# The own rows of two graph layers in four buffers, and the next load ahead of the store

## The edit

`xt` and its semaphores `loaded` become four instead of three, in all three layers. A load waits for the users of the group four back instead of three back. SP issues the load of group 0 first, and then in turn k the load of group k + 1, ahead of the store of group k - 3 (k - 5 in layer 2).

```diff
-        xt = [sb(f"xt{h}", [P, W, D]) for h in range(3)]
+        xt = [sb(f"xt{h}", [P, W, D]) for h in range(4)]
...
-        loaded = [sem(f"loaded{h}") for h in range(3)]
+        loaded = [sem(f"loaded{h}") for h in range(4)]
...
             def load(k):
-                if k >= 3:
-                    sp.wait_ge(y_ps, k - 2)
-                    sp.wait_ge(pre_ready, k - 2)
-                sp.dma_start(xt[k % 3][:, :, :], group8(T[old], k)).then_inc(loaded[k % 3], 16)
+                if k >= 4:
+                    sp.wait_ge(y_ps, k - 3)
+                    sp.wait_ge(pre_ready, k - 3)
+                sp.dma_start(xt[k % 4][:, :, :], group8(T[old], k)).then_inc(loaded[k % 4], 16)
...
             lag = 5 if decode else 3
+            load(0)
             for k in range(G + lag):
-                if k < G:
-                    load(k)
+                if k + 1 < G:
+                    load(k + 1)
                 if decode and 3 <= k < G + 3:
                     load_x(k - 3)
                 if k >= lag:
                     store(k - lag)
```

More of the change, by code:

```diff
@@ L2707, in gather_sum @@
                 pe.wait_ge(diag_ready, k + 1)
-                pe.wait_ge(loaded[k % 3], 16 * (k // 3) + 16)
+                pe.wait_ge(loaded[k % 4], 16 * (k // 4) + 16)
                 for s in range(W):
-                    last = t.matmul(y[:, s * P:(s + 1) * P], xt[k % 3][:, s, :], diag[h][:, s, :], start=False, stop=s % 4 == 3, skip_group_check=True)
+                    last = t.matmul(y[:, s * P:(s + 1) * P], xt[k % 4][:, s, :], diag[h][:, s, :], start=False, stop=s % 4 == 3, skip_group_check=True)
                 last.then_inc(y_ps, 1)
@@ L2840, in statistics @@
                 dve.wait_ge(o_ps, k + 1)
-                dve.wait_ge(loaded[k % 3], 16 * (k // 3) + 16)
+                dve.wait_ge(loaded[k % 4], 16 * (k // 4) + 16)
                 if k >= 2:
                     dve.wait_ge(norm_ready, k - 1)
-                v.tensor_tensor(pre[h][:, :, :], psO[k % nps][:, :, :], xt[k % 3][:, :, :], ALU.add).then_inc(pre_ready, 1)
+                v.tensor_tensor(pre[h][:, :, :], psO[k % nps][:, :, :], xt[k % 4][:, :, :], ALU.add).then_inc(pre_ready, 1)
                 dve.wait_ge(pre_ready, k + 1)
```

## What the kernel has to compute

```python
x = jax.nn.relu(X @ W_enc0 + b_enc0)
x = x @ W_enc1 + b_enc1
for _ in range(msg_steps):                      # 3
    h = x @ W_conv
    msg = h[row] * norm[:, None]                # edges, and a loop at every node
    agg = jax.ops.segment_sum(msg, col, num_segments=n) + b_conv
    x = _layer_norm(x + agg, ln_g, ln_b)
x = jax.nn.relu(x @ W_dec0 + b_dec0)
x = x @ W_dec1 + b_dec1
```

## Where the time went without the edit

| | before |
|---|---|
| time, median of 3 (lowest to highest) | 6306.14 us (6299.54 to 6309.47) |
| the profiled execution: its time, its span | 6306.09 us, 6304.3 us |
| busy over the span: PE, DVE, POOL, ACT | 4516.2, 3821.0, 2931.8, 2719.0 us |
| from the first to the last store, layer 0 | 3301.4 to 4204.3 us |
| from the first to the last store, layer 1 | 4246.6 to 5157.1 us |
| loads of `xt`, median from issue to landing, from `scratch_xa`, `scratch_xb` | 4.3, 5.2 us |

### Its profile

The page is one execution under the profiler, slowest core; times in us unless marked ns, Lnnn a source line. Parts: engine busy times, 40 slices in busy tenths (PEclk is TensorE's granted clock), DMA queues, the critical chain, the costliest instruction groups (busy, mean ns, idle before and its releaser), DMA issues. The chain is left out here.

```text
span 6304.3 us, 81309 instructions
## 1 busy us (share of the span) xinstructions
PE 4516.2 (72%) x27295; PEld 3660.8 (58%) x27295; DVE 3821.0 (61%) x10691; ACT 2719.0 (43%) x5869; POOL 2931.8 (47%) x3036
## 2 busy tenths in 40 slices
PE   0542267666766668867777777867778869999996
PEld 0431144444444448857766666656666658888884
DVE  4999533333333335632238888878888876666663
ACT  0011011111111113334447777767767756676663
POOL 1000477776777630100026666656666655555551
PEclk9999855555555556689998898988988889999997
DMA  3001911111111112223335545545544543333331
GB/s 73 1 1 26 92 11 10 10 10 10 11 10 10 10 29 61 85 83 113 117 113 158 152 153 155 156 128 158 153 152 152 152 131 99 100 100 97 100 100 38
DMA packets 439419, 523.52 MB, mean 83 GB/s; under 512 B 201897, under 2 KB 334611, under 8 KB 438803
## 3 DMA queue, kind: packets, MB, share of 16 engines
q1 hardware_dynamic: 331219, 374.11, 19.6%
q0 software_dynamic: 94976, 133.29, 10.9%
q10 hardware_dynamic: 12768, 10.44, 0.5%
HBM read 332.02 MB, written 193.16 MB: 83 GB/s over the span
## 5 line engine op out<-in xcount | busy, mean ns | idle before, releaser
L2692 POOL DMA_INDIRECT l_row<-scratch_xa,fast_rho_i x1176 | 1142.4, 971 | 1402.4 <-POOLq L133 622.6
L2788 ACT ACTIVATE l_norm<-l_pre,l_mean 128x128 f32<-128x128 f32 x2352 | 937.3, 481 | 139.1 <-DVE l_mean L2860 139.1
L2706 PE MATMUL l_psY<-l_hot,l_row 128*128 128x171 f32 (+1 forms) x3528 | 637.6, 335 | 239.3 <-DVE l_hot L2833 161.5
L2710 PE MATMUL l_psY<-l_diag,l_xt 128*128 128x128 f32 x4704 | 659.8, 300 | 207.3 <-DMA l_xt<-scratch_xa 105.9
L2710 PEld LDWEIGHTS l_psY<-l_diag,l_xt 128*128 128x128 f32 x4704 | 624.8, 212 | 242.6 <-issue 230.6
L2706 PEld LDWEIGHTS l_psY<-l_hot,l_row 128*128 128x128 f32 x3528 | 585.3, 209 | 303.5 <-DVE l_hot L2833 178.3
L2692 POOL DMA_INDIRECT l_row<-scratch_xb,fast_rho_i x588 | 585.4, 996 | 368.0 <-issue 163.5
L2721 PE MATMUL l_psO<-k_w_conv,l_yT 128*128 128x128 f32 x4704 | 698.4, 293 | 0.0
L2120 POOL DMA_INDIRECT g_row<-scratch_rows,fast_src_i x588 | 555.0, 944 | 292.4 <-issue 152.7
L2721 PEld LDWEIGHTS l_psO<-k_w_conv,l_yT 128*128 128x128 f32 x4704 | 586.2, 196 | 142.2 <-issue 142.2
L2844 DVE TENSOR_TENSOR l_pre<-l_psO,l_xt 128x1024 f32<-128x1024 f32 x294 | 358.8, 1220 | 477.0 <-PE l_psO L2721 476.9
(11 more groups left out here) (308 smaller groups left out, 7705.0 us busy)
## 6 DMA issues: line engine op xcount, KB each, us to landing
l_xt<-scratch_xa SPq DMA_DIRECT2D x196, 512.0 KB, 4.3
scratch_xa<-f_xo SPq DMA_DIRECT2D x98, 512.0 KB
scratch_xb<-l_xo SPq DMA_DIRECT2D x98, 512.0 KB
l_xt<-scratch_xb SPq DMA_DIRECT2D x98, 512.0 KB, 5.2
scratch_xa<-l_xo SPq DMA_DIRECT2D x98, 512.0 KB
l_row<-scratch_xa,fast_rho_i POOLq DMA_INDIRECT x1176
scratch_rows<-q_row ACTq DMA_DIRECT2D x14, 728.0 KB, 6.0
j_row<-scratch_rows SPq DMA_DIRECT2D x14, 728.0 KB, 7.5
```

The source lines that it names most:

```text
L2692: pool.indirect_dma_start(row[h][:, b, :], None, T[old][:, :], bass.IndirectOffsetOnAxis(ap=F["rho_i"][:, s:s + 1], axis=0)).then_inc(rows ...
L2706: t.matmul(y[:, CUT[b]:CUT[b + 1]], row[k % 3][:, b, :], hot[h][:, b, 0:wide_of(b)], start=b % 3 == 0, stop=False, skip_group_check=True)
L2710: last = t.matmul(y[:, s * P:(s + 1) * P], xt[k % 3][:, s, :], diag[h][:, s, :], start=False, stop=s % 4 == 3, skip_group_check=True)
L2788: last = nc.scalar.activation(norm[h][:, s, :], pre[h][:, s, :], ACT.Identity, bias=mn[:, 1, s:s + 1], scale=mn[:, 5, s:s + 1])
```

## Timing with the edit

The kernel now needs 3.1% less time.

The changed kernel takes 6109.44 us at the median of five executions (6105.34 to 6122.06), beside 6309.47 us for the kernel before (6299.54 to 6316.76): a ratio of 0.969, with a 95% interval from 0.9672 to 0.9709. It is faster. The profiled execution took 6109.44 us, its span is 6107.6 us.

The account below looks back on a forecast made before the run. The prediction took DVE to set the pace in layers 0 and 1, in a loop over PE and SP. Removing 174.7 us of DVE's waits would give 6131 us; keeping back some 17 us gave 6148 us, range 6122 to 6210 us.

Parts of the forecast that it names:

- The cause: Layers 0 and 1: own-row loads issue only behind a finished group's store; the change issues them about 8.49 us sooner.
- DVE's waits: Layers 0 and 1: DVE's waiting for the product can come off, 83.2 and 91.5 us, together 174.7 us.
- The step that failed: Layers 0 and 1: 174.7 us of DVE's waits off gives 6131 us; some 17 us kept back, so 6148 us.
- The part kept back: Layers 0 and 1: some 17 us not counted as gain, since slower matmuls (3.75 us) may still make DVE wait.
- Layer 2, the third message step: Layer 2 keeps its time: PE is busy for all 980 us, so an earlier load shortens nothing.
- The feared collision: All three layers: loads collide with neighbour-row gathers, 0.3 us at each of 98 groups per layer, about 6394 us; slower 0.04.

## Review

### Why the prediction was right in direction and wrong in size

**The cause was named, and the runs bear it out.** The forecast was that SP's loads of the nodes' own rows come too late, that TensorE's (PE's) sums and with them VectorE (DVE) are held up, and that an earlier load takes DVE's waits off. In the kernel before, SyncE (SP) issued each load of own rows behind a store that waits for the end of DVE's gain and bias. The load then landed after PE wanted it, PE's sums came late, and at about every second group of 1024 nodes DVE stood idle in front of its addition: 174.7 us in layers 0 and 1, the first two of the three message steps, together. With the load issued a turn earlier that wait is 1.6 us, and the two layers take 1629.0 us in place of 1813.4 us, 184.4 us less. With the new order and the old three buffers the layers also take 814.3 and 814.6 us, and the kernel is as fast within what was measured: beside the kernel before on one chip, the whole change has a ratio of 0.9718 and the order alone 0.9734, with overlapping intervals. With four buffers and the old order the kernel takes as long as before (1.0014 of it, 1.0 to 1.0027). So the main cause is the place of the load in SP's program; the fourth buffer moves no time that was measured.

The Trainium skill has a rule that bears on this. By "DMA: Bandwidth & Descriptors", section "Anatomy of one DMA — SWDGE (gpsimd) path", DMA engines do not wait on semaphores; a wait for one is made by the sequencer that issues, before it hands the transfer over. The section is on transfers that GpSimd issues, and SP's loads here agree with it: with three buffers in the new order the load left 2.90 us after one store and 5.57 us ahead of the next, when its own condition was met; in the old order it left 0.42 us behind the store, at 4408.61, though the addition that frees its buffer had ended 6.07 us before (4401.31 + 1.23 = 4402.54).

**The step that failed is the sum, in three terms.** The forecast took the 174.7 us of DVE's waits and kept 17 us of it back, for a gain of 158 us; the profiled spans differ by 196.7 us.

1. The part kept back. It was meant for stretches of slow matmuls that would go on holding DVE, read from matmuls that took 3.75 us on one group. They came with the late load and were no condition of their own: with the order changed, the same matmuls take 2.05 us, the granted clock in these layers is 0.99 in place of 0.88 to 0.89, and DVE's wait is 1.6 us. PE's waits did not go away, but got shorter: the longest is 1.6 us in place of 3.1 us. Nearly all of DVE's waits came off, 173.1 us.
2. What the waits do not count. DVE's busy time, for the same instructions, fell from 763.43 to 757.31 us in layer 0 and from 762.55 to 757.43 us in layer 1, 11.2 us together. Most of it is overlap: an addition that need not wait begins at 4512.81, while the one-hots ahead of it end at 4511.09 + 1.80 = 4512.89, and one that waits begins after them. In the traces of the two layers 87 additions begin 0.08 us ahead of that end before the change and 186 after it; 99 times 0.08 us is 7.9 us. The rest was not traced to a cause. With the 11.2 us, 173.1 + 11.2 = 184.3 us, and the layers lost 184.4 us.
3. A stage that the change does not touch. 11.7 us of the difference lie ahead of layer 0, where the nodes' stage took 320.2 us after and 332.2 us before. When both kernels ran again it was 333.8 us with the change and 320.8 us without: chance, and it happened to fall on the favourable side of this comparison.

The range's lower end, 6122 us, left room for 184 us, about what the layers gave. Without the third term the profiled execution would have stood at some 6121 us, at the very edge: that it lies 13 us below the range, and not 1 us, is luck. The old kernel's own time counts too: in two later sets of runs it took 6280.12 and 6289.30 us in place of 6309.47 us, and the whole change gained 176.2 us beside the latter (6113.13 us). What makes the old kernel differ so was not found; its layers 0 and 1 took 1806.9 us in a trace of the later runs, in place of 1813.4 us, and its nodes' stage was the short one.

**Layer 2, the third message step, was read rightly.** PE is busy for all 980 us of a stretch of that layer both before and after, and the time from the last store of layer 1 to the end is 1147.2 us before and 1146.6 us after.

**The feared collision did not come.** The forecast's way to a slower time was that loads moved forward would hold up the gathers of the neighbours' rows on GpSimd (POOL). Between the first and the last store of layers 0 and 1 PE nowhere waits for gathered rows, though the DMA rate there rose from 153 and 151 GB/s to 168 GB/s, and layer 2 kept its time.

**What paces the layers now.** DVE, as far as the runs show. It is busy for 757 of 814 us, and PE waits for its one-hots (115.6 us in layer 0) and nowhere for gathered rows. With the bias addition left out of the changed kernel, 1.22 us a group, the layers took 765.4 and 766.1 us, 0.50 us a group less. The margin to the next limit is thus about 0.5 us a group. POOL's gathers got shorter in that run too (568.15 us in place of 614.34 us in layer 0), so it does not part the two engines by itself. Which engine comes next stays open.

### What to carry to other kernels

In a queue that runs in program order, look at what stands in front of a load, not only at the load's own conditions: a store that waits for the end of a group makes the next load wait for it as well, and moving the load ahead costs no memory as long as its buffer is free by then, as the run with the order alone shows. Before adding a buffer, find in the trace what the load really waits for; here the buffer was not it. And when the waits that a change removes are added up, ask whether slow matmuls right behind those very waits are a result of them; here they were, and the share kept back for them was too much.

### What the runs showed of the hardware

TensorE's clock fell at the long waits within a pair of groups. The windows view of the kernel before, over two neighbouring groups of layer 1 (length, busy times, granted clock, DMA share, GB/s), and PE's first matmuls in the first of them:

```profile
4408.00:4418.00 10.00, 6.68 (x30) 5.84 (x29) 9.43 (x31) 7.90 (x22) 4.75 (x5) 0.66 0.54 167
4418.00:4428.00 10.00, 9.02 (x64) 7.67 (x63) 7.04 (x22) 6.26 (x18) 7.83 (x8) 1.00 0.45 129
```

```profile
4409.93 2.69 PE L2706 MATMUL l_psY<-l_hot,l_row 128*128 128x171 f32 x12 [1.93 <-DVE l_hot L2833]
```

In the stretch where PE waits 1.93 us for the one-hots and 1.40 us for the load the clock is 0.66 of 2.4 GHz on average, so partly at the lower of its levels, 1.2 GHz; in the next one it is at 2.4 GHz throughout. Not every gap does this: in the changed kernel PE waits 1.26 us for the one-hots and 0.34 us for the diagonals in each group, and the clock of the layers is 0.99. The late load so cost twice: its own wait, and slower matmuls behind it (3.75 us in place of 2.05 us for the 16 on the own rows). What each of the two held DVE up for was not measured apart.

The time of the nodes' stage comes in two sizes, whatever the kernel. Its beginning (2340 to 2400 us), in the first trace of the kernel before and in its second:

```profile
2340.00:2400.00 60.00, 41.74 (x223) 40.69 (x224) 17.82 (x31) 12.57 (x18) 8.54 (x6) 0.59 0.22 61
```

```profile
2340.00:2400.00 60.00, 43.41 (x309) 42.06 (x309) 24.76 (x34) 18.50 (x26) 8.53 (x6) 0.75 0.26 73
```

The long form, 332.2 us, goes with a clock of 0.59 here, the short one, 320.8 us, with 0.75. The other traces agree: 0.59 in the other long one, 333.8 us, and 0.73 to 0.78 in those of 320.2 to 321.9 us. The change's second run has executions of 6105.22, 6107.49, 6118.77 and 6119.85 us, two pairs about 12 us apart, which fits; what decides between the forms, and whether the clock is cause or result, is not known.

A gather that POOL starts during DVE's gain, a product of two tensors in SBUF, is drawn out: 1.91 us in place of 0.94 to 0.95 us in the changed kernel. It began at 4508.82 and ended at 4510.73, 0.82 us after the gain's end at 4508.69 + 1.22 = 4509.91, as if held until then. In the kernel before one of 1.45 us also ended 0.82 us after the gain's end. Beside DVE's addition to `pre`, which has one input in PSUM, a gather took 0.95 us. The Trainium skill states such a rule in "SBUF — State Buffer", section "Who interferes with whom": a DVE instruction with two SBUF inputs contends with a GpSimd instruction that reads SBUF. The traces agree, by these 0.82 us; the gather takes its offsets, `fast_rho_i`, from SBUF. In these layers it held up nothing, since PE did not wait for the gathered rows.
